# Partial sums of the fourth pair's split layer 2 in the PSUM banks of logits and turned gates

## The edit

For `s == 3` the two partial sums go to banks 2 and 3 instead of 4 and 5. The waits follow: the fourth split layer 2 waits for the second half's gates to be copied out of bank 2, the fifth for the third pair's sum, which frees banks 4 and 5; `fold_sum` waits for the fourth copy on ScalarE, and the first part of `layer2_last` for the fourth sum.

```diff
-        ps_part = [banks[:, 4 + r, :] for r in range(2)]
+        ps_part = [[banks[:, (2 if s == 3 else 4) + r, :] for r in range(2)] for s in range(SPLIT)]
...
-                nc.scalar.activation(YA[s % 2][:, :], ps_part[1], ACT.Identity, bias=B2T[:, p:p + 1])\
+                nc.scalar.activation(YA[s % 2][:, :], ps_part[s][1], ACT.Identity, bias=B2T[:, p:p + 1])\
...
-                nc.vector.tensor_tensor(YS[s % 4][:, :], ps_part[0], YA[s % 2][:, :], ALU.add).then_inc(ysum_ready, 1)
+                nc.vector.tensor_tensor(YS[s % 4][:, :], ps_part[s][0], YA[s % 2][:, :], ALU.add).then_inc(ysum_ready, 1)
...
                 if s == 0:
                     pe.wait_ge(t_ready, IMAGES)
+                elif s == 3:
+                    pe.wait_ge(gateT_ready, HALVES)
                 else:
-                    pe.wait_ge(ysum_ready, s)
+                    pe.wait_ge(ysum_ready, min(s, 3))
...
-                            mm = nc.tensor.matmul(ps_part[r][C * k:C * k + C, :], W2F[rows, J * (2 * p + k) + j, :],
+                            mm = nc.tensor.matmul(ps_part[s][r][C * k:C * k + C, :], W2F[rows, J * (2 * p + k) + j, :],
...
                 pe.wait_ge(acc_ready, PAIRS - 1)
-                pe.wait_ge(scaled_ready, HALVES)
+                pe.wait_ge(part_kept, PAIRS)
...
                 if c == 0:
-                    pe.wait_ge(gateT_ready, HALVES)
+                    pe.wait_ge(ysum_ready, PAIRS)
```

## The computation

```python
logits = xt @ Wr + br
top_p, top_idx = jax.lax.top_k(softmax(logits), 2)
weights = top_p / top_p.sum(axis=-1, keepdims=True)
xn = (xt - mu) * jax.lax.rsqrt(var + LN_EPS)
xe = xn[None, :, :] * ln_g[:, None, :] + ln_b[:, None, :]
h = gelu(einsum('end,edh->enh', xe, W1) + b1)      # layer 1: 64 -> 256
y = einsum('enh,ehd->end', h, W2) + b2             # layer 2: 256 -> 64
out = t + (weights * y of the two chosen experts).sum()
```

## Where the time went without the edit

| | before |
|---|---|
| median of 3 runs | 58.21 us (57.95 to 58.24) |
| the profiled execution's own time | 58.52 us |
| its span in the trace | 56.7 us |
| TensorE matmul (PE) | 51.0 us, 90% of the span |
| TensorE weight load (PEld) | 30.3 us, 53% |
| VectorE (DVE) | 41.3 us, 73% |
| ScalarE (ACT) | 35.3 us, 62% |
| GpSimd (POOL) | 24.3 us, 43% |
| granted TensorE clock | 1.00 |
| chain that ended last | PE 69%, DVE 19%, issue 5%, ACT 1% |

### Its profile

One profiled execution on the slowest core, in us unless ns is written; L12 is line 12 of the kernel. 1 busy time (PEld: TensorE's weight loads), 2 busy tenths in 40 slices (PEclk: granted clock), 3 DMA queues, 4 the chain that ended last, 5 costly groups with the idle time before them and its releaser, 6 DMA issues.

```text
span 56.7 us, 1636 instructions
## 1 busy us (share of the span) xinstructions
PE 51.0 (90%) x554; PEld 30.3 (53%) x554; DVE 41.3 (73%) x175; ACT 35.3 (62%) x79; POOL 24.3 (43%) x48
## 2 busy tenths in 40 slices
PE   4999979998869999999999979999999999959920
PEld 2341846985756986762474724744746633306610
DVE  3179479697999798999189999298380799399630
ACT  4500386991693959979879698488897890620000
POOL 4039671000059989949279920005868000710000
PEclk9999999999999999999999999999999999999999
DMA  0451367994000000000000462468998103000012
GB/s 0 103 113 25 94 133 231 246 350 148 1 6 12 0 0 0 0 12 6 0 5 13 131 188 68 120 195 224 259 248 240 26 6 93 0 0 0 0 39 54
DMA packets 4584, 4.80 MB, mean 85 GB/s; under 512 B 2204, under 2 KB 3040, under 8 KB 4576
## 3 DMA queue, kind: packets, MB, share of 16 engines
q1 hardware_dynamic: 4256, 4.67, 29.7%
q10 hardware_dynamic: 320, 0.03, 0.5%
HBM read 4.41 MB, written 0.29 MB: 83 GB/s over the span
## 4 chain that ended last, share of the span: by engine, by line
PE 69%; DVE 19%; issue 5%; ACT 1%; DVEq 0%
PE banks L1055 18%; PE banks L1083 13%; PE banks L924 9%; PE banks L989 4%; PE banks L1036 4%; PE banks L962 4%; PE banks L1125 3%; PE banks L1096 3%; DVE PTS L610 2%; DVE HG L754 2%; PE banks L1139 2%; PE banks L941 2%; PE banks L932 2%; DVE KS L593 2%; PE banks L949 1%
## 5 line engine op out<-in xcount | busy, mean ns | idle before, releaser
L489 ACT ACTIVATE H<-banks,PF 128x512 f32<-128x512 f32 x32 | 19.6, 687 | 4.0 <-PE banks L1055 3.3
L1055 PE MATMUL banks<-XE,W1F 64*64 64x256 f32 x224 | 14.1, 380 | 0.0
L1055 PEld LDWEIGHTS banks<-XE,W1F 64*64 64x64 f32 x224 | 9.2, 133 | 4.7 <-issue 3.1
L383 POOL TENSOR_TENSOR acc<-acc,gated 128x512 f32<-128x512 f32 x4 | 5.5, 1367 | 11.4 <-DVE gated L744 6.5
L1083 PE MATMUL banks<-H,W2F 64*64 64x512 f32 x80 | 9.7, 596 | 0.4 <-issue 0.4
L366 POOL TENSOR_SCALAR XE<-XF,PF,LB 128x256 f32<-128x256 f32 x14 | 7.7, 564 | 1.4 <-ACT XF L467 1.4
L733 DVE TENSOR_TENSOR YS<-banks,YA 128x512 f32<-128x512 f32 x5 | 3.5, 690 | 4.7 <-ACT YA L499 4.7
L344 POOL TENSOR_TENSOR rs<-base,half 128x2 f32<-128x2 f32 x4 | 2.8, 700 | 8.6 <-DVE base L646 8.4
L924 PE MATMUL banks<-const-bfloat16-1.0 128*128 128x512 bf16 x11 | 5.1, 627 | 0.8 <-PEq L1252 0.8
L1083 PEld LDWEIGHTS banks<-H,W2F 64*64 64x64 f32 x80 | 3.1, 132 | 4.0 <-issue 3.8
L450 ACT ACTIVATE PR<-banks,nmax 128x256 f32<-128x256 f32 x8 | 3.8, 480 | 1.7 <-DVE nmax L605 1.7
(11 more groups left out here) (92 smaller groups left out, 81.2 us busy)
## 6 DMA issues: line engine op xcount, KB each, us to landing
GS<-gates_kept SPq DMA_DIRECT2D x14, 128.0 KB, 3.7
W1F<-in_w_dram SPq DMA_DIRECT2D x1, 768.0 KB, 5.7
W2F<-in_w_dram SPq DMA_DIRECT2D x1, 512.0 KB, 5.2
G<-gates_kept SPq DMA_DIRECT2D x2, 256.0 KB, 4.2
W1F<-in_w_dram SPq DMA_DIRECT2D x1, 256.0 KB, 3.5
out_dram<-res SPq DMA_DIRECT2D x4, 64.0 KB, 1.6
X<-in_x_dram SPq DMA_DIRECT2D x2, 64.0 KB, 1.9
X<-in_x_dram SPq DMA_DIRECT2D x1, 128.0 KB, 2.6
```

The source lines that it names most:

```text
L383: nc.gpsimd.tensor_tensor(acc[h][:, :], acc[h][:, :], gated[s % 2][:, :], ALU.add).then_inc(acc_ready, 1)
L489: nc.scalar.activation(H[:, r, :].rearrange("p (t n) -> p t n", t=PT), ps_z[z_slot(g // J)][:, :, PIX * j:PIX * j + PIX], ACT.Gelu, bias=P ...
L1055: mm = nc.tensor.matmul(ps_z[z_slot(q)][C * c:C * c + C, k, PIX * j:PIX * j + PIX], W1F[rows, e, j, C * c:C * c + C], XE[h][rows, e, :], s ...
```

## Timing with the edit

The edit saved 0.81% of the run time.

The changed kernel is faster: 57.84 us (median of 20 runs, 57.48 to 58.22) against 58.27 us (20 runs of the kernel before, 57.95 to 58.67). The ratio is 0.9919 with a 95% interval of 0.9899 to 0.9938, which is 0.36 to 0.59 us less.

A forecast was written before the change was run, and what follows sets the result against it. The prediction took TensorE to bound the stretch from 34 to 48 us. It took a saving of 0 to 0.02 us off 58.21 us, with added waits costing nothing, and forecast 58.15 us, in a range of 57.9 to 58.4.

The forecast's parts named there:

- TensorE bounds this stretch, and nothing waits in it: From 34 to 48 us the chain of waits runs through TensorE alone, without a piece of waiting; split layer 2 takes 1.92 us.
- The loads begin 0.07 us after the sum, but the sum's wait adds at most 0.01 us, twice: Before the fourth and fifth split layers 2, at 37.71 and 41.35 us: freeing them from the sums saves 0 to 0.02 us.
- The weight loader is idle 0.40 us with the wait, and 0.39 us in front of the transposes and the last full layer 2 without one, so that this is what any turn from layer 1 costs: Weight loads before split layers 2, transposes (44.99 us) and layer 2 (48.47 us): turning from layer 1 to another operand costs 0.39 us.
- The waits that the change adds are off the path, and nothing behind moves: Added waits at the fourth pair, transposes and last layer 2 end early, by 34.1, 40.5 and 41.28 us; nothing behind moves.
- The way to slower: Evictions from the logits' banks run against TensorE's nearby writes, each some 0.15 us longer: 58.5 us; chance of over 0.5% slower 0.09.

## Afterwards

### Why the prediction was wrong

The main cause of the gain is that two waits of TensorE, each of which cost it 0.2 us, are gone. Before a split layer 2 (one that writes two partial sums to two PSUM banks) TensorE had to wait until VectorE had added up those of the step before, which freed the banks; in front of the fourth and fifth split layers 2 that sum ended too late, at 37.64 and 41.28 us. With its own pair of banks for the fourth step, the same layers start 1.73 and 1.72 us after the start of the layer 1 ahead of them instead of 1.91. The stretch from the third split layer 2 to the transposes behind the fifth shrinks by 0.40 us (10.90 to 10.50), against 0.43 us between the medians; 0.37 us of it are these two starts, and the rest are 0.01 to 0.02 us at other starts. Three runs show that it is the waits: with the new banks but the old waits the kernel took 58.29 us beside 58.24 of before; with only one of the two waits freed, 58.00; and with the old banks and waits, but a copy and a sum of half the columns, 57.82.

Step by step:

- *TensorE bounds this stretch, and nothing waits in it.* The first half was right: what was saved came through to the end, since from the transposes to the last addition both kernels take 9.63 us. The second was read out of a chain of waits without a waiting piece, in which a split layer 2 takes 1.92 us. The wait was inside the 1.92 us. The Trainium skill's page "Perfetto Trace Analysis", section "Tensor Engine Instruction (MATMUL, LD_WEIGHTS)", says that the end of a TensorE instruction in a profile is estimated from its size and an SBUF delay and not observed. The trace fits that: two units of layer 1 are shown with 1.94 us whether the next matmul starts after 1.91 us, having waited, or after 1.73, so that they cover the wait and TensorE seems busy 10.89 of 10.90 us.
- *The loads begin 0.07 us after the sum, but the sum's wait adds at most 0.01 us, twice.* This is the step that failed: the wait cost 0.20 us, twice. The 0.07 us was the delay from the sum's end to the load that waited for it. With the old waits and the new banks it is 0.07 and 0.08 us again; with the sums cut to half the columns they end 0.19 us ahead of the loads, and the loads no longer sit idle.
- *The weight loader is idle 0.40 us with the wait, and 0.39 us in front of the transposes and the last full layer 2 without one, so that this is what any turn from layer 1 costs.* This was the reason for the step above, and it compared unlike tiles. The transposes and the full layer 2 (not split) load weights of 128 rows, the split layer 2 loads 64 rows, as layer 1 does. With the full layer 2 cut into 64 rows, its 0.39 us of idle loader fell to nothing. That the two figures agree to 0.01 us looks like chance; no run links them.
- *The waits that the change adds are off the path, and nothing behind moves.* Right for the added waits: no new idle time appears, and the transposes still find 0.39 us in front of them. What lies behind did move, by the 0.40 us saved.
- *The way to slower: evictions from the new banks take some 0.15 us more.* No run shows that term: the copy and the sum of the fourth pair take 0.69 us each from either pair of banks.
- *58.15 us, 57.9 to 58.4.* A saving of 0 to 0.02 us from 58.21 gives 58.19 to 58.21 us; the forecast of 58.15 lies below its own sum, and the range came from the spread of three runs.

A fair comparison stood in the trace of the kernel before, earlier than the part that was read. These are the weight loads of the second split layer 2, with the same shapes, behind a unit of layer 1, and then, from the chain of waits, the first split layer 2, both of the kernel before:

```profile
29.46 0.40 PEld L1083 LDWEIGHTS banks<-H,W2F 64*64 64x64 f32 x8
```

```profile
25.62 1.72 PE banks L1083 x16
```

Without a late sum, the same loads have no idle time in front of them, and the same matmuls occupy 1.72 us of the chain instead of 1.92. (Only layer 2's own piece compares in that first case: the layer 1 ahead of it has 1.89 us in the chain, with 0.16 us of idle loader between its two units.) The difference of 0.20 us, twice, is the gain that was to be had: 58.21 - 0.40 = 57.81 us, where 57.84 was measured.

Another row spoke against chance. The third split layer 2 waits for the second sum, and in the kernel before its load also comes 0.07 us after that sum's end (33.31 + 0.68 = 33.99), this time with 0.36 us of visible idle time in front of its matmuls:

```profile
33.31 0.68 DVE L733 TENSOR_TENSOR YS<-banks,YA 128x512 f32<-128x512 f32 x1
...
34.06 0.24 PEld L1083 LDWEIGHTS banks<-H,W2F 64*64 64x64 f32 x8 [0.52 <-issue]
34.09 1.95 PE L1083 MATMUL banks<-H,W2F 64*64 64x512 f32 x16 [0.36 <-issue]
```

The changed kernel has the same 0.07 and 0.36 us there. So a wait of this kind seems to be left in it; no run frees it, and what it costs is not shown.

A late load costs less than its lateness. Freed, the loads of the fourth split layer 2 start 1.52 us behind layer 1's group of 28 loads (37.07 - 35.55); held, 1.87 us (37.71 - 35.84). So the load was 0.35 us late, and the matmuls only 0.18 us (1.91 - 1.73): freed, the loads begin 0.21 us ahead of their matmuls (37.07 and 37.28), held, 0.03 us (37.71 and 37.74).

### What to carry to other kernels

When an engine that looks busy starts a few hundredths of a microsecond (here 0.07 or 0.08) after an event that it has a semaphore wait on, and does so each time, take it as a wait until an instruction of the same shape, with no such wait, shows otherwise. Look for that instruction elsewhere in the same trace: the same loop body in an earlier step is better than a neighbour with another tile shape. For TensorE, compare the distance between starts and the idle time of the weight loader, not the busy share or the gaps between matmuls.

### What the runs showed of the hardware that was not expected

A weight load of 64 rows runs ahead under the matmuls of layer 1's 64-row tiles, while one of 128 rows does not: no idle loader in front of the first kind and 0.39 us in front of the second, with the same layer 1 ahead. The loads of 128 rows at 22.34 us in the kernel before, in the attention part behind a unit of layer 1, have the same 0.39 us. The Trainium skill's page "TensorE: Matmul & The Clock Gate", section "The mechanism" of its part on packing small matmuls, states that weight loads overlap matmuls in flight only where their row groups differ. The loads of 128 rows agree with that, since they touch every row group, and cut into 64 rows the same layer lost its idle time. The 64-row loads go further than that rule: in the changed kernel, layer 1's last four matmuls start from 37.06 to 37.11 us and cover both row halves, and the first loads of the fourth split layer 2, on both halves too, start among them, from 37.07 us on. Why 64-row loads can do so and 128-row loads cannot is not shown.
